# Attention over 1601 keys: the values matmul of a group's last tile moved ahead of the next group's scores

**Trace summary.** How to read it: one execution, slowest core, us unless ns; L and a number is a source line. 1 busy time by engine, 2 the same in 40 slices (tenths; PEclk the granted TensorE clock), 3 DMA queues, 4 the chain that set the end, 5 groups by cost and what they waited for, 6 DMA issues and landing times. The chain is left out here.

```text
span 2122.9 us, 27241 instructions
## 1 busy us (share of the span) xinstructions
PE 1982.3 (93%) x10186; PEld 1100.5 (52%) x10186; DVE 1269.1 (60%) x2541; ACT 893.8 (42%) x1791; POOL 528.3 (25%) x454
## 2 busy tenths in 40 slices
PE   7989999999999999899989999999999999965994
PEld 5666567745676567746643333433433343334773
DVE  5423765366633764367777777777776777741343
ACT  3412211221112211121118888778777977841221
POOL 4311000210001000000034223236324531426664
PEclk9999999999999999999999999999999999986997
DMA  8743000110001000110226383345335432215986
GB/s 286 213 200 111 1 1 11 45 43 1 1 21 62 1 1 11 34 28 16 44 79 129 85 259 81 80 120 123 90 70 146 104 57 43 73 62 164 251 182 157
DMA packets 101531, 184.97 MB, mean 87 GB/s; under 512 B 38151, under 2 KB 62549, under 8 KB 100120
## 3 DMA queue, kind: packets, MB, share of 16 engines
q1 hardware_dynamic: 83000, 153.24, 26.8%
q0 software_dynamic: 18400, 30.00, 6.3%
HBM read 127.38 MB, written 65.25 MB: 91 GB/s over the span
## 5 line engine op out<-in xcount | busy, mean ns | idle before, releaser
L2216 DVE CUSTOM_DVE_ANT_0 ps<-ps,maskN 128x801 f32<-128x801 f32 x480 | 467.7, 1014 | 129.5 <-PE ps L2009 126.3
L2189 ACT ACTIVATE d_prob<-ps 128x512 f32<-128x512 f32 (+1 forms) x832 | 473.4, 597 | 158.3 <-PE ps L2039 153.2
L856 PE MATMUL ps<-vx_or_keys,b_xT 128*128 128x512 f32 x512 | 240.3, 597 | 4.9 <-DVE val_or_prob L1209 4.9
L840 PE MATMUL ps<-oxB,og_or_pT 128*128 128x256 f32 x1024 | 241.1, 380 | 0.0
L2051 PE MATMUL ps<-d_prob,vaug 128*32 128x512 f32 (+1 forms) x1664 | 226.6, 610 | 0.3 <-ACT d_prob L2189 0.3
L840 PEld LDWEIGHTS ps<-oxB,og_or_pT 128*128 128x128 f32 x1024 | 190.5, 190 | 37.4 <-issue 11.2
L2038 PE MATMUL ps<-maskT,identb 128*128 128x512 bf16 (+1 forms) x498 | 192.2, 386 | 5.7 <-DVE d_oN L2248 1.7
L1095 ACT ACTIVATE prob_or_gate<-ps,b_mx 128x512 f32<-128x512 f32 (+3 forms) x128 | 66.1, 525 | 289.4 <-DVE b_mx L1200 289.4
L2185 ACT CAST ps<-maskT 128x512 f32<-128x512 bf16 (+1 forms) x310 | 185.6, 599 | 0.0
L260 POOL DMA_INDIRECT table<-xr,slot x128 | 128.6, 1005 | 177.5 <-PE ps L2039 140.8
L1209 DVE TENSOR_TENSOR val_or_prob<-ps,b_gm 128x512 f32<-128x512 f32 x128 | 88.4, 691 | 107.1 <-PE ps L856 107.0
(11 more groups left out here) (321 smaller groups left out, 2807.8 us busy)
## 6 DMA issues: line engine op xcount, KB each, us to landing
c_rawT<-in_maskT SPq DMA_DIRECT2D x24, 512.0 KB
vx_or_keys<-k_parts SPq DMA_DIRECT2D x60, 200.1 KB, 7.2
k_parts<-x_k SPq DMA_DIRECT2D x16, 600.4 KB
table<-xr POOLq DMA_DIRECT2D x16, 578.0 KB
e_buf<-table SPq DMA_DIRECT2D x32, 289.0 KB
raw<-in_mask SPq DMA_DIRECT2D x10, 800.5 KB, 4.2
vx_or_keys<-in_D_w SPq DMA_DIRECT2D x12, 640.0 KB, 5.5
e_w<-in_D_w SPq DMA_DIRECT2D x12, 640.0 KB
```

Of the source, the lines that this page charges most:

```text
L840: mm = pe.matmul(ps[:, 6 + t // 2, (t % 2) * D:(t % 2 + 1) * D], og[:, e, t * P:(t + 1) * P], oxB[:, p, e, :], start=first and t % 2 == 0, ...
L856: mm = pe.matmul(ps[:, bank, :], xTB[:, c, t * P:(t + 1) * P], vxB[:, c, h, :], start=c == 0, stop=c == NC - 1)
L2189: nc.scalar.activation(prob[0:w, T % 2, h, :], ps[0:w, BANKS[GH * T + h], :], ACT.Exp, scale=SCALE_C).then_inc(exped, 1)
L2216: v.tensor_tensor_reduce(banks, banks, maskN[:, t, MO[half]:MO[half] + w], 1.0, -3.0e38, ALU.add, ALU.max, mp[:, t, h, half:half + 1]).the ...
```

**Old kernel.**

| what | value |
|---|---|
| time, median of 3 (lowest to highest) | 2119.87 us (2118.2 to 2124.66) |
| the profiled execution's own time | 2124.66 us |
| its span in the trace | 2122.9 us |
| granted TensorE clock, mean | 0.971 |
| PE busy | 1982.3 us, 93% of the span |
| DVE busy | 1269.1 us, 60% |
| ACT busy | 893.8 us, 42% |
| POOL busy | 528.3 us, 25% |

**Task.**

```python
def _L1_xattn_ref(q, k, v, mask, ...):
    qp = (q @ wq_w.T + wq_b).reshape(N, -1, HEADS, HEAD_DIM)
    kp = (k @ wk_w.T + wk_b).reshape(N, -1, HEADS, HEAD_DIM)
    vp = (v @ wv_w.T + wv_b).reshape(N, -1, HEADS, HEAD_DIM)
    energy = jnp.einsum('nqhd,nkhd->nhqk', qp, kp)
    energy = jnp.where(mask == 0, jnp.float32(-1e+20), energy)
    attention = jax.nn.softmax(energy / np.float32(np.sqrt(EMBED)), axis=3)
    out = jnp.einsum('nhql,nlhd->nqhd', attention, vp).reshape(N, -1, EMBED)
    return out @ fo_w.T + fo_b
...
x = x + _L0_xattn_ref(_layernorm(x), ctx_1024, ...)
x = x + _L0_ffn_ref(_layernorm(x), ...)
x = x + _L1_xattn_ref(_layernorm(x), ctx_1024, ctx_1024, mask, ...)
x = x + _L1_ffn_ref(_layernorm(x), ...)
```

**Patch.** The time order of one tile's matmuls is altered where groups meet. In a group's first tile (`i` = 0) the maximum and the values matmul of the previous group's last tile now come ahead of the scores, where they stood between the second and the third score. In a group's last tile the transposes of the maxima move from ahead of the values matmul to behind it and the third score. The three maxima of each tile stay three, and the order inside the other tiles of groups 0 to 14 is the same. ScalarE reads `ACC` ahead of the first exponential of a group instead of ahead of the third. No instruction is added or removed.

```diff
                 for i in range(NKT):
                     T = NKT * G + i
+                    among = i >= 1 and G + 1 < NGB
+                    if i == 0:
+                        next_maximum()
+                        if T:
+                            values(T - 1)
                     score(T, 0)
                     score(T, 1)
+                    next_maximum()
+                    if among:
+                        values(T - 1)
+                    score(T, 2)
                     if i == NKT - 1 and G + 1 < NGB:
                         turn_maxima(G + 1)
-                    next_maximum()
-                    among = i == 0 or G + 1 < NGB
-                    if T and among:
-                        values(T - 1)
-                    score(T, 2)
-                    next_maximum()
+                    if among:
+                        next_maximum()
                     score(T, 3)
                     next_maximum()
-                    if not among:
+                    if i and not among:
                         values(T - 1)
                     if i == 2 and G >= 1:
                         turn_out(G - 1)
@@ -2173,12 +2178,12 @@
                 b, g = divmod(G, NG)
                 for i in range(NKT):
                     T, w = NKT * G + i, KW[i]
+                    if i == 0 and G >= 1:
+                        act.wait_ge(pv_mm, NKT * G)
+                        if G >= 2:
+                            filled_by(act, ("o", G - 2))
+                        nc.scalar.copy(acc[:, :], ps[:, ACC, :]).then_inc(acc_ev, 1)
                     for h in range(GH):
-                        if (i, h) == (0, 2) and G >= 1:
-                            act.wait_ge(pv_mm, NKT * G)
-                            if G >= 2:
-                                filled_by(act, ("o", G - 2))
-                            nc.scalar.copy(acc[:, :], ps[:, ACC, :]).then_inc(acc_ev, 1)
                         later = GH * T + h + 1
                         if 1 <= h < GH - 1 and MASKS[later][0] == "act":
                             bank_free(act, FREE[later])
```

**Predicted.** TensorE was taken to bound the stage; about 1.0 us of new idle time at 14 boundaries (14 us), less about 0.1 us each, gave +13 us and a forecast of 2133 us, range 2121 to 2142.

**After the run.** New time over old: 1.0107, so slower.

| | kernel before | kernel after |
|---|---|---|
| time, median (lowest to highest) | 2121.86 us (2118.2 to 2124.66, 4 runs) | 2141.96 us (2138.61 to 2150.46, 4 runs) |
| ratio after / before | | 1.0107, interval 1.0083 to 1.0133 |
| first to last transposes of the maxima (L2017) | 748.4 us | 764.0 us |

The change made the kernel about 1% slower. Three more executions of the kernel after took 2144.62, 2146.76 and 2146.93 us; the median of all seven untraced ones is 2144.62 us, 22.8 us above the kernel before, and that is what the ratio says. The traced execution of the kernel after took 2123.06 us and is not typical of its time, for a reason that lies outside the attention stage. It is told with the fourth experiment. The stage itself can be compared.

The account below looks back on a forecast made before the run.

Parts of the forecast that it names:

- TensorE bounds the attention stage: Attention stage, 1150 to 1850 us: TensorE is the limit, its named waits adding up to under 20 us.
- no work changes: Whole change: no work is added or taken away, and the work after the resumption stays the same amount.
- a wait for VectorE's copy of the rows: Start of the next group: its first maximum waits for the copied rows, resuming at 1348.1 instead of 1347.04.
- the size of the loss at one boundary: Where two groups meet: a new TensorE idle stretch of about 1.0 us, the length of the values matmul.
- 0.1 us that was to come back: Each boundary: about 0.1 us may be regained where the values matmul no longer waits for the last exponential.
- the 13 us predicted: Whole kernel: 14 us of new idle time at 14 boundaries, less about 0.1 us each, giving +13 us.
- ScalarE's early read of the accumulator: Before a group's first exponential: delays exponentials roughly as much as TensorE is late, so counted as nothing.
- the values matmul fills the gap in the last group: Last group's boundary: no maxima there, so the values matmul fills the gap and no loss is counted.
- The way to the other side: Attention stage: TensorE's 5.6 and 9.7 us waits vanish, ending near 2113 us; chance of over 0.3% faster 0.08.

Follow-up runs that it names:

- the fourth experiment: The kernel after, unchanged, run again for a second trace: 2144.25 us, ratio 1.0087 to the kernel before.

**Why the prediction had the cause right and its size too small.**

At the end of a group TensorE transposes the softmax maxima of the next one, VectorE copies the transposed rows, and the next group begins with a matmul that reads the copied rows.

The prediction said that TensorE bounds the attention stage and that no work changes. That held: PE's busy time in one group was 50.2 us before and 50.0 us after (49.98 and 49.77 us in another), while each of the two groups took 1.3 us longer. Some matmul records are missing in the trace after; in a second trace of that kernel, with 299 records in the second of these groups against 298 before, it has 50.24 us.

It said that moving the transposes of the maxima behind the values matmul opens a wait for VectorE's copy of the rows, in front of the first maximum of the next group. That is the main cause of the slowdown, and it comes from the move of the transposes, not from that of the values matmul ahead of the next group's scores. The kernel after shows this wait 14 times at 1.07 us, 14.9 us in all, where the kernel before shows 0.2 us; with nothing but the transposes moved, the kernel took 2142.82 us against 2124.44 us, the same ratio as the whole change within its interval (1.009, against 1.0107 and 1.0087 in two measurements of the whole change); with the transposes put back and the rest of the change kept, that wait fell to 0.2 us and the kernel to 2131.51 us.

The step that failed is the size of the loss at one boundary, put at 1.0 us less 0.1 us that was to come back; it measured 1.25 us. The transposes were moved behind two things, the values matmul and the third score, and the prediction counted only the first. The timeline of the kernel after gives the terms: the values start at 1353.94, the third score at 1354.93 and the transposes at 1355.27, so the move costs 0.99 us for the values and 0.34 us for the score with the gap behind it, 1.33 us together. From the start of the transposes to the start of the copies it is 1.09 us in both kernels, and the copies take 1.31 us in both, so the whole 1.33 us arrives at the next group. From the second score of the last tile to the first matmul of the next group it was 2.77 us before (1344.28 to 1347.05) and 4.10 us after (1353.63 to 1357.73). The two ends in the kernel before:

```profile
1344.28 0.38 PE L2039 MATMUL ps<-vx_or_keys 99*65 99x512 bf16 x1
...
1347.05 0.39 PE L2038 MATMUL ps<-maskT,identb 128*128 128x512 bf16 x1
```

Not all of the 1.33 us is new idle time. Counted from the moment at which the next matmul could have started, TensorE stood idle 0.16 us before (its last score starts at 1346.67, and 0.22 us later is 1346.89) and 1.26 us after, which is 1.10 us more. Of the other 0.23 us, 0.13 us are an overlap that was lost (transposes and values together take 1.84 us before and 1.97 us after), and 0.10 us a longer step behind the third score (0.34 against 0.24 us).

Measured from one group's transposes to the next one's, eight groups at a granted clock of 1.00 in both traces are longer by 1.25 us in the mean, and ten groups of a second pair of traces by 1.26 us. 14 of them make 17.5 us, and the last boundary adds 1.0 us, 18.5 us in all against the 13 us predicted. The timed ratios 1.0107 and 1.0087 are 22.7 and 18.5 us; what the first has above 18.5 us stays open. With it the kernel after stands at 2144.62 us, above the 2142 us at which the predicted range ended.

The wait of 1.07 us in the list understates the loss, since the recorded end of a matmul lies past the moment at which the next one may start: the fourth score's record is 0.41 us long and back-to-back scores start 0.22 us apart. The 0.19 us between them belong to the idle stretch. The Trainium skill says of the record (Perfetto Trace Analysis, "Summary: the profiler window per engine type") that the end of a TensorE instruction in the profile is an estimate. This trace, with records that reach past the next one's start, fits that and does not prove it.

The 0.1 us a boundary that was to come back, where the values matmul no longer waits for the last exponential, did not. The prediction took the values matmul to be held by the last exponential in the kernel before. The experiments show this wait to be a cost of the new order instead: with the transposes put back the values matmul waited 7.0 us in 15 waits for the last exponential, and each group was 0.44 us longer than before. In the kernel after 14 of these waits are hidden behind the longer one for the rows.

Counting nothing for ScalarE's early read of the accumulator was right in effect: with the read left late and the transposes moved, a group lost the same 1.25 us. ScalarE idles 2.0 us ahead of the early read in the kernel after and then runs five exponentials in a row, and between 1150 and 1866 us a values matmul waited for an exponential only once, 0.7 us at the last boundary. The early read was not tried by itself.

The prediction said that the values matmul fills the gap in the last group, which has no maxima to make, and counted nothing there. It fills the gap in part. In the kernel after, the second score of the tile ahead and the values matmul are these:

```profile
1860.30 0.38 PE L2039 MATMUL ps<-qS,vx_or_keys 99*65 99x512 bf16 x1
...
1864.01 1.06 PE L2051 MATMUL ps<-d_prob,vaug 65*32 65x512 f32 x8 [0.68 <-ACT d_prob L2194]
```

The values matmul waits 0.68 us for the exponential of the score just made. From that second score to the last read of the accumulator it was 38.8 us before (1844.67 to 1883.5) and 39.8 us after (1860.30 to 1900.1), so this boundary lost about 1.0 us too.

The way to the other side, that ScalarE and VectorE catch up and their waits vanish, did not happen: PE's wait for VectorE's reductions was 9.7 us before and 10.1 us after, that for ScalarE's masks 5.6 and 5.3 us. Of the 1.33 us lost at the boundary looked at, the groups keep 1.25 us, so at most a tenth of a microsecond comes back.

That the values matmul did not pass the waiting maximum is what makes the order matter here. In the kernel after its last exponential has ended at 1357.29 (1356.70 plus 0.59), but it begins only at 1358.17, behind the maximum of 1357.73 that ended the idle stretch. With the values matmul ahead of the maximum that waits for the rows, and nothing else changed, a group was 0.78 us longer than before instead of 1.25 us, and the kernel took 2137.96 us. The Trainium skill states the rule in "TensorE: Matmul & The Clock Gate", under "Step-by-step: what each phase is for": only weight loads are pulled ahead, and matmuls stay in program order. The trace agrees for this wait, but not everywhere: in the kernel before, three of the values matmuls are recorded 0.05 us ahead of three transposes that precede them in the program.

**What to carry to other kernels.**

When an engine is full, look for the round trips in which it waits for another engine's answer, and list everything that runs between the request and the use of the answer; where the engine already waits for the answer, as here, each item moved ahead of the request delays the answer by its full length at every round. Count all the items that an edit moves, not only the largest. And a matmul meant to fill a gap must not itself depend on the last thing made ahead of it.

To compare two kernels of which single executions differ by several microseconds, take the same loop body at the same granted clock in both traces: here such groups, apart from groups 2, 6 and 10, repeated within 0.1 us, while the whole stage differed by up to 3.7 us between executions of one kernel.

**What the runs showed of the hardware.**

A granted clock of 0.97 over one group cost 1.6 us (54.2 against 52.6 us, group 8 of the kernel after), and the groups it falls on differ between executions of the same kernel: one trace of the kernel after has it in groups 1 and 4 (and 0.96 in group 3), the other in groups 8, 9, 10 and 13.

Matmuls did not always start in the order of the program. In the kernel before, three of the values matmuls are recorded from 1345.26 on, while three transposes that stand ahead of them in the program start only from 1345.31 on:

```profile
1345.26 0.63 PE L2051 MATMUL ps<-d_prob,vaug 128*32 128x512 f32 x3
1345.31 0.33 PE L2017 MATMUL ps<-identb,d_m 128*3 128x128 bf16 x3
```

The values of heads 0 to 2 write partitions 0 to 95 and the transposes partitions 96 to 98. Transposes and values together took 1.84 us there (1344.59 to 1346.43). In the kernel after, where the third score stands between them, the values took 0.99 us (1353.94 to 1354.93) and the transposes 0.98 us (1355.27 to 1356.25), 1.97 us in all. That the different partitions allow the overlap is a reading of these starts and was not tried by itself.

The standstill in the experts stage, 15 to 28 us in six of seven traces and missing in one, which took about 20 us less for that part, was not expected either, and its cause is open.
